# An adaLN feed-forward kernel: the copy of the turned gated rows goes from ACT to POOL

**Trace summary.** How to read it: one execution, slowest core, us unless ns; L and a number is a source line. 1 busy time by engine, 2 the same in 40 slices (tenths; PEclk the granted TensorE clock), 3 DMA queues, 4 the chain that set the end, 5 groups by cost and what they waited for, 6 DMA issues and landing times.

```text
span 176.1 us, 4154 instructions
## 1 busy us (share of the span) xinstructions
PE 167.3 (95%) x1055; PEld 154.0 (87%) x1055; DVE 146.8 (83%) x343; ACT 138.0 (78%) x267; POOL 117.4 (67%) x235
## 2 busy tenths in 40 slices
PE   7999987999989999999999999999999999999573
PEld 2578876999989999999999999999999999999573
DVE  1787998989699999998889889888888987788952
ACT  2288978898689888888988888888889888897630
POOL 1579975988747887778767758586767683336630
PEclk9999999999999999999999999999999999999979
DMA  5992210223434434333334333433333332233521
GB/s 148 325 378 80 60 32 4 66 72 115 112 89 112 113 84 126 88 95 105 97 101 112 99 103 112 112 100 99 93 99 89 104 82 67 75 86 86 151 80 60
DMA packets 26637, 18.52 MB, mean 105 GB/s; under 512 B 13313, under 2 KB 25474, under 8 KB 26626
## 3 DMA queue, kind: packets, MB, share of 16 engines
q1 hardware_dynamic: 26626, 18.40, 36.4%
HBM read 11.44 MB, written 4.19 MB: 89 GB/s over the span
## 4 chain that ended last, share of the span: by engine, by line
PE 65%; ACT 3%; DVE 3%; DMA 2%; issue 2%; DVEq 0%; ACTq 0%; SPq 0%
PE ps_x L514 33%; PE ps_out L563 19%; PE ps_h L496 10%; DMA turned<-gq 2%; PE ps_x L563 2%; ACT iqT L641 1%; DVE y L831 1%; PE ps_turn_h L504 1%; DVE gq L819 1%; DVE gq L812 1%; ACT r L681 0%; DVE g L756 0%; ACT rr L684 0%; ACT gg L701 0%; ACT hq L630 0%
## 5 line engine op out<-in xcount | busy, mean ns | idle before, releaser
L514 PE MATMUL ps_x<-w_hi,xqT 128*128 128x352 f32 x256 | 82.7, 325 | 0.7 <-ACT xqT L634 0.7
L514 PE MATMUL ps_x<-w_lo,xqT 128*128 128x352 f32 x256 | 82.0, 322 | 0.0
L514 PEld LDWEIGHTS ps_x<-w_hi,xqT 128*128 128x128 f32 x256 | 48.1, 188 | 1.8 <-ACT xqT L634 1.6
L514 PEld LDWEIGHTS ps_x<-w_lo,xqT 128*128 128x128 f32 x256 | 48.1, 188 | 0.0
L563 PE MATMUL ps_out<-w_hi,iqT 128*128 128x256 f32 x174 | 45.1, 296 | 0.5 <-DVE y L831 0.5
L459 POOL TENSOR_TENSOR powers<-squares,exponents 128x3 f32<-128x3 f32 x32 | 28.3, 883 | 18.0 <-DVE squares L744 15.8
L563 PEld LDWEIGHTS ps_out<-w_hi,iqT 128*128 128x128 f32 x174 | 32.9, 189 | 3.7 <-issue 0.8
L563 PE MATMUL ps_out<-w_lo,iqT 128*128 128x256 f32 x145 | 35.8, 282 | 0.0
L731 DVE SCALAR_TENSOR_TENSOR g<-ps_x,squares,rr 128x704 f32<-128x704 f32 x31 | 29.4, 949 | 7.0 <-ACT rr L684 6.7
L496 PE MATMUL ps_h<-w2c_sb,zT 128*128 128x256 f32 x128 | 34.2, 391 | 0.9 <-DVE squares L783 0.9
L812 DVE SCALAR_TENSOR_TENSOR gq<-g,powers,normw_rows 128x512 int8<-128x512 f32 x64 | 32.9, 554 | 1.9 <-POOL powers L459 1.7
(11 more groups left out here) (80 smaller groups left out, 187.0 us busy)
## 6 DMA issues: line engine op xcount, KB each, us to landing
x_res<-x SPq DMA_DIRECT2D x32, 128.0 KB, 2.2
out<-y SPq DMA_DIRECT2D x32, 128.0 KB, 2.0
xT<-x_turned SPq DMA_DIRECT2D x31, 128.0 KB, 2.3
w_raw<-w SPq DMA_DIRECT2D x4, 352.0 KB, 6.3
w_raw<-w SPq DMA_DIRECT2D x2, 384.0 KB, 6.0
turned<-gq SPq DMA_TRANSPOSE x28, 2.3
normw_rows<-norm_w SPq DMA_DIRECT2D x1, 352.0 KB, 6.3
head_sb<-head SPq DMA_DIRECT2D x1, 321.0 KB, 3.2
```

Of the source, the lines that this page charges most:

```text
L514: last = pe.matmul(ps[:, bank, 0:HB], xqT[:, t.j, k, :], w[:, part, bank, k, :], start=(n == 0), stop=(n == len(parts) - 1))
```

**Timings so far.**

| what | value |
|---|---|
| time, median of 3 (lowest, highest) | 179.46 us (177.21, 179.48) |
| profiled execution: own time, span | 177.87 us, 176.1 us |
| busy: PE, DVE, ACT, POOL | 167.3, 146.8, 138.0, 117.4 us |
| share of PE in the chain that ended last | 65% |
| `powers` on POOL (L459), x32 | 28.3 us, mean 883 ns |
| copy to `iqT` on ACT (L641), x27 | 22.6 us, mean 837 ns |
| `gq`, all but its last columns, on DVE (L812), x64 | 32.9 us, mean 554 ns |
| `inner` peak on DVE (L744), x31 | 32.2 us, mean 1040 ns |

**Task.**

```python
def _L0_cond_ref(v, q, W3, b3, W2, b2):
    q_emb = relu(q @ W3 + b3)
    x = (n * v + sum(v, axis=1, keepdims=True)) * q_emb[:, None, :]
    return relu(x @ W2 + b2)

def _quant_input(x):
    s = 127.0 / clip(max(abs(x), axis=-1, keepdims=True), 1e-05, None)
    return clip(round(x * s), -128.0, 127.0) / s

def _L0_ffn_ref(x, w13, w2, norm_w):          # w13 (1408, 256), w2 (256, 704)
    x13 = einsum('bsd,fd->bsf', _quant_input(x), w13)
    x1, x3 = split(x13, 2, axis=-1)
    gated = square(relu(x1)) * x3
    inner = gated * rsqrt(mean(gated * gated, axis=-1, keepdims=True) + NORM_EPS) * norm_w
    return einsum('bsh,dh->bsd', _quant_input(inner), w2)

x = x + _L0_ffn_ref(_L0_cond_ref(x, cond, W3, b3, W2, b2), w13, w2, norm_w)
```

**Change tried.** In steps 6 to 29 the copy of tile s-2 (tiles 4 to 27) is no longer in ScalarE's program but at the end of POOL's step, behind `inv2` of tile s. The copy reads and writes the same buffers. The transpose DMA of a tile now also waits until the copy of the tile two before, which read the same half of `turned`, is done. Two more semaphore increments keep the waits in order.

```diff
@@ sync engine, step(s)
                 t = s.ahead(-1)
                 if t.live and by_dma(t):
+                    if not t.before(DMA_FROM + 2):
+
+                        done(sp, iqT_ready, t.ahead(-2))
+                        sp.sem_inc(turn_asked, 1)
                     done(sp, gq_ready, t)
                     sp.sem_inc(turn_asked, 1)
                     sp.dma_start_transpose(turned[:, t.j, :, :], gq[:, t.j, :].bitcast(I16)).then_inc(turned_ready[t.j], 16)
@@ gpsimd
+            def leave_turn_by_pool(t):
+
+                wait_turned(pool, t)
+                done(pool, out_ready, t.ahead(-2))
+                pool.sem_inc(copy_asked, 1)
+                pool.tensor_copy(out=iqT[:, t.j, :, :].rearrange("p (k b) n -> p k b n", b=2),
+                                 in_=turned[:, t.j, :, :].rearrange("p k n -> p (k n)").bitcast(I8).rearrange("p (k n b) -> p k b n", k=TURNS, b=2)).then_inc(iqT_ready, 1)
...
-            def leave_turn_by_pool(t):
-
-                wait_turned(pool, t)
-                done(pool, out_ready, t.ahead(-2))
-                done(pool, iqT_ready, t.ahead(-1))
...
@@ gpsimd, end of step(s)
                 if s.before(DOWN_BEHIND):
                     scale_x(s.ahead(SCALE_AHEAD))
+                if not s.before(LOOP_FROM) and s.ahead(2).live:
+                    leave_turn_by_pool(s.ahead(-TURN_BEHIND))
+                if s.first_is(LOOP_FROM - 1):
+
+                    done(pool, iqT_ready, s.ahead(-TURN_BEHIND))
@@ scalar, step(s)
                 full = not s.before(LOOP_FROM) and s.live and not s.first_is(TILES - 2)
                 if full:
-                    leave_turn(s.ahead(-TURN_BEHIND))
                     if s.ahead(ROUND_AHEAD).live:
                         hidden_normed(s.ahead(ROUND_AHEAD))
```

More of the change, by code:

```diff
@@ L218, in adaln_ffn_kernel @@
         turned_ready = [sem(f"turned_ready{j}") for j in range(2)]
+        copy_asked = sem("copy_asked")
         turn_asked = sem("turn_asked")
@@ L418, in scale_x @@
                                    ALU.add).then_inc(zT_ready, 1)
-            def leave_turn_by_pool(t):
-                wait_turned(pool, t)
-                done(pool, out_ready, t.ahead(-2))
-                done(pool, iqT_ready, t.ahead(-1))
-                pool.tensor_copy(out=iqT[:, t.j, :, :].rearrange("p (k b) n -> p k b n", b=2),
-                                 in_=turned[:, t.j, :, :].rearrange("p k n -> p (k n)").bitcast(I8).rearrange("p (k n b) -> p k b n", k=TURNS, b=2)).then_inc(iqT_ready, 1)
             pool.wait_ge(qemb_ready, 1)
```

**Predicted.** TensorE, at about 4.84 us per step, was taken as the limit, with the DVE and POOL loop becoming longer. 0.17 us per step over 24 steps gave 179.46 + 4.1 = 183.6 us, 8 times in 10 between 178.6 and 188.5.

**After the run.** The kernel now needs 13.1% more time.

The changed kernel takes 202.26 us (median), against 179.19 us for the kernel before (177.21 to 179.48): the ratio is 1.131, with an interval of 1.121 to 1.142. One of its four executions took 217.07 us, at a granted clock of 0.937, and the ratio leaves it out. The loss is 23 us, and the span grew by 24.3 us. The prediction, 183.6 us with a range up to 188.5, had the direction and missed the size.

The account below looks back on a forecast made before the run.

Parts of the forecast that it names:

- the slack of the copy's reader: TensorE's use of iqT, the rows the moved copy writes: claimed to have about 2 us to spare.
- ACT's relief: Taking the 0.84 us copy off ACT: nothing directly in full pace, well under 1 us from gaps of earlier stretches.
- the load on POOL and DVE: A 0.96 us copy in POOL behind inv, while DVE still rounds: likeliest 0.17 us per step, 4.1 us over 24 steps.
- the loop over DVE and POOL: Powers, rounding, y, peak, powers: 4.67 us without the ACT wait, 5.24 us with the copy, against TensorE's step of 4.84 us.
- the stretch: DVE's last rounding instruction beside POOL's copy: 0.92 us instead of 0.35, adding 0.57 us to the loop.
- the discount from 0.40 to 0.17 us per step: Loop's excess over TensorE's step, 0.4 us, taken as 0.17 for overlap: a gate wait, and y to powers possibly shorter.
- The other waits of the change: The later transposes: claimed to have slack of several us.

**Why the prediction failed.**

**The main cause is that the copy came too late, not that POOL had too much to do.** The changed kernel took 202.26 us against 179.19, and TensorE stood idle for 21.7 us of its span ahead of the down product, until POOL's copy was done. With the copy taken one tile earlier, at the same place of the same engine, that idle time was 0.2 us and the time 184.05 us, beside 176.72 us for the kernel before on that chip.

**The step that failed: the slack of the copy's reader.** The prediction gave TensorE's use of the copied rows a slack of about 2 us. It names no rows for it. About 2 us come out if the copy follows the `inv` that starts at 98.72 us of the trace before and lasts 0.53 us, and the down product at 102.64 us is taken for its reader; but those are two different tiles. This is the kernel before (ACT's copy, the powers and inv of POOL, the first matmul of the down product):

```profile
98.30 0.84 ACT L641 ACTIVATE iqT<-turned 128x768 fp32r<-128x768 int8 x1
...
102.24 0.86 POOL L459 TENSOR_TENSOR powers<-squares,exponents 128x3 f32<-128x3 f32 x1 [0.89 <-DVE squares L744]
...
102.64 0.37 PE L563 MATMUL ps_out<-w_hi,iqT 128*128 128x256 f32 x1
...
103.45 0.70 POOL L464 TENSOR_TENSOR inv<-steps,powers 128x1 f32<-128x1 f32 x1
```

ACT's copy of tile s-2 at 98.30 us stands in its step s, and the down product that reads it starts at 102.64 us, 3.5 us after its end. POOL's step s ends much later than ACT's: its powers need the peak of tile s and start only at 102.24 us, and inv ends at 103.45 + 0.70 = 104.15 us. A copy of 0.96 us behind it ends at 105.1 us, 2.5 us after the down product wants it. The numbers were in the trace before; by them there is no slack but a delay. So the prediction's sum had no term for this wait, and it measured 21.7 us. The first down product behind a copy moved to POOL waited 2.67 us, and later ones 0.4 to 1.3 us each.

**Why the wait comes again in every step.** A late start that nothing fed back would be paid once. Here the down product stands ahead of the next up product in TensorE's program, and its result is needed for y, which stands ahead of the peak in DVE's; both lead to the powers, and the copy stands behind these. With the copy behind powers and not behind inv2 the kernel took 192.99 us: 0.63 us less from powers to copy in the mean, and 0.34 us less per step (5.54 against 5.88 us). That is about half, as a loop that closes over two steps, by way of the up product, gives. The way over y closes in one step; it shows in the changed kernel in 7 waits of y for the down product, 3.0 us in all, and what it adds stays open.

**No gain from ACT's relief was seen, as forecast.** In full pace TensorE was busy 20.00 of 20 us before. The kernel before with a spare copy added to POOL (186.87 us, ACT's copies kept) and the kernel with the copies moved one tile earlier (184.05 us) have overlapping intervals and the same step, 5.13 to 5.22 us. No run relieved ACT without loading POOL, so for the kernel before it is argued and not measured.

**Right as a mechanism, but small in the changed kernel: the load on POOL and DVE.** The prediction had DVE's last rounding instruction go from 0.35 to 0.92 us beside a copy on POOL and the loop over DVE and POOL from 4.67 to at most 5.24 us, and took 4.1 us in all. With the copy one tile earlier this instruction took 0.91 us, the loop 5.14 to 5.21 us, and the loss was 7.3 us. From powers to rounding, from there to y, and from y to the next powers it was 0.90, 2.47 and 1.77 us, where the prediction's terms, with the stretch, were 1.04, 2.49 and 1.71 us. A spare copy on POOL that nothing waits for gave the same step. So the mechanism holds, and the discount from 0.40 to 0.17 us per step was too large. In the changed kernel itself it hardly acted, since DVE waited for ACT's `rr` ahead of the gate by then (1.25 us ahead of 115.38), the copy ran beside the gate, and the last rounding instruction took 0.34 us. Behind each copy between 103 and 134 us POOL even stood idle for 1.0 to 1.2 us, until the larger part of the rounding was done. Only the first and largest one, which the end of the copy reaches in some steps, grew from 756 to 842 ns in the mean (60 to 140 us). That is about 2 us over 24 steps, so this load is at most a small part of the 23 us.

**The other waits of the change cost nothing that the trace shows.** The transposes, which now also wait for an earlier copy, start 0.1 us after the rounding ends (117.62 against 117.18 + 0.34 us), as before.

**What to carry to other kernels.**

In a software pipeline, write the tile number beside each row before taking a slack from a trace: "step s" of one engine may lie most of a step later than "step s" of another, and here what was put down as about 2 us of slack was a delay of 2.5 us. When work moves to another engine, ask what its new place stands behind, and whether that depends on the reader of the work; such a loop is paid in every step, and taking the item one tile earlier may open it. Here that took TensorE's wait from 21.7 to 0.2 us. The load that the move adds is a separate price: measure it with a spare copy that nobody waits for.

**What the runs showed of the hardware.**

The same copy on POOL takes 0.82 us beside the gate, 0.96 us beside the rounding, and 1.49 us beside the peak; the rounding goes from 0.35 to 0.91 us. In the rounding and the peak both large inputs lie in SBUF; in the gate one lies in PSUM, and there neither it (0.95 us) nor the copy (0.82 us) is stretched. The Trainium skill, page "SBUF — State Buffer", section "Who interferes with whom", says that a DVE instruction with two SBUF inputs contends with a GpSimd instruction that reads SBUF. It also says that a DVE instruction with at most one SBUF input, outside the 2-port modes, does not contend with GpSimd. The traces agree with both: the last rounding instruction is stretched and ends 0.14 us after the copy (102.52 + 0.91 against 102.33 + 0.96 with the copy one tile earlier), and the gate keeps its time. As the instruction takes 0.35 us alone, these rows do not show that it stood still for the whole copy.
